# Two passes over the expert stage's order of work, two sums moved to VectorE, and the token mean read from PSUM

## The edit

In the expert phase: `g_ok` and the logits go by halves of two tiles instead of chunks of four; outputs 12 to 15 move from ahead of `routing` into it; outputs, next pair's `x3`, biases, squares and deviation change places in the queues; ScalarE takes the square root and the exponential before the next pair's gates 2 and 3; the second copy of the dense weights is written by VectorE with a broadcast source instead of by ScalarE; GpSimd's second `halve` waits for `ex_ok`, the end of the routing; `msq` and `lm` read the accumulator `raw` instead of `mean`, with `rsum` scaled by 1/D; and the sum over the router's weights goes behind the gate computation. In the attention phase the last chunks' sums (`is_drained`) go from GpSimd to VectorE. In the feed-forward phase the first `take` comes ahead of the passages' loop.

```diff
+        def is_drained(it, k):
+            return it is ITS and k >= AFTER_F
...
             def inverse_sums(it, k):
-                if g is None:
+                if g is None or is_drained(it, k):
                     return
...
+                    if is_drained(it, k):
+                        dve.wait_ge(i_mm, g - 1)
+                        last_sum(zf[(k - AFTER_I) % 2][:, 0:2, :], pe_, ze_mul, ze_sum, g)
                     products(bz[:], vf[(k - AFTER_I) % 2], po_, zo_mul)
+                    if is_drained(it, k):
+                        last_sum(zf[(k - AFTER_I) % 2][:, 2:4, :], po_, zo_mul, zo_sum, g)
...
-                if o <= 12 or is_last(i):
+                if (o <= 12 or is_last(i)) and not (first(i) and o == 0):
                     take(i, s, o)
...
             mask_step(0, 0, 0, GT)
+            take(0, 0, 0)
...
# gpsimd
                     halve(i + 1, 0)
+                    pool.wait_ge(ex_ok, 2 * (i + 1))
                     halve(i + 1, 1)
# tensor: the rw_ps sum over rt goes from behind halo_mm to behind back_mm
-            def logits(i, s, c):
-                pe.wait_ge(x3_ok, NH * i + CH * (c + 1))
+            def logits(i, s, h):
+                pe.wait_ge(x3_ok, NH * i + h + 1)
...
-                pe.wait_ge(wd2_ok, i + 1)
+                pe.wait_ge(wd_ok, QT * (i + 1))
...
                 squares(i, 1)
-                logits(i, s, 2)
+                logits(i, s, 4)
                 biases(0, 1, 2)
+                logits(i, s, 5)
+                logits(i, s, 6)
                 biases(3, 4, 5)
-                logits(i, s, 3)
                 if not is_last(i):
                     deviation(i + 1, 1 - s, u + s)
+                logits(i, s, 7)
+                biases(6, 7, 8)
                 squares(i, 2)
-                biases(6, 7, 8)
+                biases(9, 10, 11)
                 squares(i, 3)
-                biases(9, 10, 11, 12, 13, 14, 15)
...
                 mm.then_inc(tr_mm, 1)
+                biases(12, 13, 14, 15)
                 if not is_last(i):
                     logits(i + 1, 1 - s, 0)
                     logits(i + 1, 1 - s, 1)
                     squares(i + 1, 0)
+                    logits(i + 1, 1 - s, 2)
+                    logits(i + 1, 1 - s, 3)
                 weights(i, s)
# scalar
-                g.then_inc(g_ok, 1)
+                    if k % HK == HK - 1:
+                        g.then_inc(g_ok, 1)
...
                 if follows:
-                    gates(i + 1, 1 - s, 2)
                     squares(i + 1, 1 - s, 0)
-                    gates(i + 1, 1 - s, 3)
                 act.wait_ge(var_ok, i + 1)
...
                 if follows:
+                    gates(i + 1, 1 - s, 2)
                     squares(i + 1, 1 - s, 1)
-                act.wait_ge(wd_ok, QT * (i + 1))
-                act.activation(wd[:, :, 1, :], wd[:, :, 0, :], ACT.Copy).then_inc(wd2_ok, 1)
...
+                if follows:
+                    gates(i + 1, 1 - s, 3)
# vector
-                if h % CH == 0:
-                    dve.wait_ge(g_ok, NCH * i + c + 1)
+                dve.wait_ge(g_ok, NH * i + h + 1)
...
-                dve.tensor_tensor(msq[:], mean[:], mean[:], ALU.mult).then_inc(step_ok, 1)
+                dve.scalar_tensor_tensor(msq[:], raw[:, :, E], 1.0 / D, mean[:], ALU.mult, ALU.mult).then_inc(step_ok, 1)
...
-                dve.tensor_tensor(lm[:], bc(mean), row(rsum), ALU.mult).then_inc(step_ok, 1)
+                dve.tensor_tensor(lm[:], raw[:, :, E:E + 1].broadcast_to([P, QT, E]), row(rsum), ALU.mult).then_inc(step_ok, 1)
...
+                outputs(12, 13)
                 if not is_last(i):
                     x3(i + 1, 1 - s, u + s, 2)
+                outputs(14, 15)
...
-                    dve.scalar_tensor_tensor(wd[:, q, 0, :], sc[:, q, :], top[:, q, TOP - 1:TOP], sc[:, q, :], ALU.is_ge, ALU.mult).then_inc(wd_ok, 1)
+                    twice = sc[:, q, :].unsqueeze(1).broadcast_to([P, 2, E])
+                    dve.scalar_tensor_tensor(wd[:, q, :, :], twice, top[:, q, TOP - 1:TOP], twice, ALU.is_ge, ALU.mult).then_inc(wd_ok, 1)
...
                 x3(i, s, u, 7)
-                outputs(3, 4, 5, 6)
+                outputs(3, 4, 5)
                 ahead(0)
-                outputs(7, 8, 9)
+                outputs(6, 7, 8)
                 ahead(1)
...
-                outputs(10, 11, 12, 13, 14, 15)
-                routing(i, s, u)
+                outputs(9, 10, 11)
+                routing(i, s, u, outputs)
```

More of the change, by code:

```diff
@@ L630, in products, with last_sum @@
                 dve.tensor_tensor(out[:, 2:4, :], src, spectrum[:, 1:3, :], ALU.mult).then_inc(mul, 1)
+            def last_sum(out, products, mul, added, g):
+                v = products[:].rearrange("p (c w) n -> p c w n", w=2)
+                dve.wait_ge(mul, 2 * (g + 1))
+                dve.tensor_tensor(out, v[:, :, 0, :], v[:, :, 1, :], ALU.add).then_inc(added, 1)
             def variance(it, k):
@@ L1984, in gates_and_experts_phase @@
         (k_in, k_set, rsum_mm, rsum_ok, g_ok, dev_mm, u_ok, x3_ok, sq_ok, half_ok, sq0_mm, lg_mm, lg_ok, tr_mm, step_ok, var_ok, std_ok, arg_ok, exp_ok, wd_ok,
-         wd2_ok, wt_mm, both_ok, low_ok, wds_ok, rw_ok, ex_ok, ex_mm, e_hi_ok, e_lo_ok, ab_mm, a1_ok, prod_ok, bias_mm, out_ok) = map(sem, (
+         wt_mm, both_ok, low_ok, wds_ok, rw_ok, ex_ok, ex_mm, e_hi_ok, e_lo_ok, ab_mm, a1_ok, prod_ok, bias_mm, out_ok) = map(sem, (
              "k3_in", "k3_set", "rsum_mm", "rsum_ok", "g3_ok", "dev3_mm", "u3_ok", "x3_ok", "sq3_ok", "sq3_half", "sq0_mm", "lg_mm", "lg_ok", "tr_mm", "step_ok", "var4_ok", "std4_ok", "arg_ok", "exp_ok", "wd_ok",
-             "wd2_ok", "wt3_mm", "w_both_ok", "w_low_ok", "wds_ok", "rw_ok", "c_parts_ok", "c_parts_mm", "e_hi_ok", "e_lo_ok", "ab_mm", "a1_ok", "prod_ok", "bias_mm", "out_ok"))
+             "wt3_mm", "w_both_ok", "w_low_ok", "wds_ok", "rw_ok", "c_parts_ok", "c_parts_mm", "e_hi_ok", "e_lo_ok", "ab_mm", "a1_ok", "prod_ok", "bias_mm", "out_ok"))
         (shift_in, fy_ok, y_mm, y_ok, halo_mm, halo_ok, tap_ok, sum_ok, mu_mm, mu_ok, cen_ok, zsq_ok, zvar_mm, zstd_ok,
@@ L2117, in _ @@
             pe.matmul(halo[:, 1, :, :], shift[:, 1, :], y[:, :, PAD:2 * PAD], start=True, stop=True).then_inc(halo_mm, 1)
[L2118 to L2121, removed]
             pe.wait_ge(s3_in[0], 16)
@@ L2132, in _ @@
             mm.then_inc(back_mm, 1)
+            pe.wait_ge(k_in, 64)
+            for k in range(KT):
+                mm = pe.matmul(rw_ps[:, 0:E], ones[:], rt[:, k, 0:E], start=k == 0, stop=k == KT - 1)
+            mm.then_inc(rsum_mm, 1)
             def deviation(i, s, u):
@@ L2154, in bias @@
                 pe.matmul(po[(KT * s + k) % RING][:], e_lo[:, k * P:(k + 1) * P], w_hi[s][:], start=False, stop=True).then_inc(bias_mm, 1)
-            def logits(i, s, c):
-                pe.wait_ge(x3_ok, NH * i + CH * (c + 1))
-                if c == 0 and least(i, 1):
+            def logits(i, s, h):
+                pe.wait_ge(x3_ok, NH * i + h + 1)
+                if h == 0 and least(i, 1):
                     pe.wait_ge(lg_ok, i)
-                for k in range(c * CK, (c + 1) * CK):
+                for k in range(h * HK, (h + 1) * HK):
                     pe.matmul(lw[0:A, :], rt[:, k, :], xr[s][:, k, :], start=k == 0, stop=False)
@@ L2225, in _ @@
             logits(0, 0, 1)
+            logits(0, 0, 2)
             squares(0, 0)
+            logits(0, 0, 3)
             pairs(pe, pair, tail)
@@ L2233, in _ @@
             act.activation(y[:, :, PAD:PAD + W], yt, ACT.Copy).then_inc(y_ok, 1)
-            act.wait_ge(rsum_mm, 1)
-            act.activation(rsum[:], rw_ps[:, 0:E], ACT.Copy).then_inc(rsum_ok, 1)
             for c in range(2):
@@ L2273, in pair @@
                     gates(i + 1, 1 - s, 1)
+                if not least(i, 1):
+                    act.wait_ge(k_in, 64)
+                    act.activation(e_hi[:], eb, ACT.Copy, scale=B_UP).then_inc(e_hi_ok, 1)
                 act.wait_ge(lg_mm, i + 1)
@@ L2277, in pair @@
                 act.activation(lgs[:], lw[0:A, :], ACT.Copy).then_inc(lg_ok, 1)
-                if not least(i, 1):
-                    act.wait_ge(k_in, 64)
-                    act.activation(e_hi[:], eb, ACT.Copy, scale=B_UP).then_inc(e_hi_ok, 1)
                 if follows:
-                    gates(i + 1, 1 - s, 2)
                     squares(i + 1, 1 - s, 0)
-                    gates(i + 1, 1 - s, 3)
                 act.wait_ge(var_ok, i + 1)
@@ L2308, in _ @@
                 gates(0, 0, c)
+                if c == 1:
+                    act.wait_ge(rsum_mm, 1)
+                    act.activation(rsum[:], rw_ps[:, 0:E], ACT.Copy, scale=1.0 / D).then_inc(rsum_ok, 1)
                 if c >= 2:
@@ L2386, in low_weights, with routing @@
                 dve.scalar_tensor_tensor(w_both[s][E:P, :], rw_ps[E:P, :], W_UP, w_both[s][E:P, :], ALU.mult, ALU.subtract).then_inc(low_ok, 1)
-            def routing(i, s, u):
```

(1 more changed line is left out.)

## What the kernel has to compute

```python
x = x + autocorrelation(layernorm(x), ctx, ctx)     # FFT correlation, top 11 lags, softmax, shifted sums
x = x + ffn(layernorm(x), W, b, A, B, gate_w, ...)  # linear layer plus a LoRA of the rank the gate picks
x = x + channel_attention(layernorm(x), ctx, ...)   # top-k channel mask, conv, sigmoid gates A_S1, A_S2
# experts, on h = layernorm(x):
logits = h @ router_weight.T + router_bias          # 64 experts
scores = softmax(logits);  topk_w, idx = top_k(scores, 8)
w_dense = scatter(topk_w at idx)                    # T x 64, zero elsewhere
x = x + h * topk_w.sum(-1) + w_dense @ expert_bias
```

## The kernel as it stood

| | |
|---|---|
| time of the profiled execution | 3329.48 us |
| its span | 3327.7 us |
| PE, DVE, ACT, POOL busy | 90%, 83%, 68%, 48% of the span |
| granted TensorE clock, mean | 0.96 |
| first and last VectorE work of the expert phase | 2886.67 us, 3322.02 us |
| GpSimd sum of two products, 128x1024 f32 (`zf`, L275) | 2365 ns |
| VectorE product, 128x1024 f32 (L629) | 1224 ns |

### One profiled run, no edit

How to read it: one execution, slowest core, us unless ns; L and a number is a source line. 1 busy time by engine, 2 the same in 40 slices (tenths; PEclk the granted TensorE clock), 3 DMA queues, 4 the chain that set the end, 5 groups by cost and what they waited for, 6 DMA issues and landing times. The chain is left out here.

```text
span 3327.7 us, 46695 instructions
## 1 busy us (share of the span) xinstructions
PE 2989.0 (90%) x12946; PEld 1599.5 (48%) x12946; DVE 2748.3 (83%) x7148; ACT 2262.8 (68%) x5947; POOL 1588.3 (48%) x1165
## 2 busy tenths in 40 slices
PE   5999999999999997999999999999999999367786
PEld 3666666666666663444444444444444444222222
DVE  4999999999999995667978788796978878568776
ACT  6788888887878753655767667586666746376662
POOL 5898998999989872001112122211212120035665
PEclk8999999999999998999999999999999999578997
DMA  5555555455654435353736447473644645425543
GB/s 195 180 155 173 166 160 176 157 171 170 183 180 155 144 95 166 108 174 100 216 119 174 159 135 213 128 202 112 198 149 150 184 127 128 154 92 205 220 170 153
DMA packets 272038, 532.17 MB, mean 160 GB/s; under 512 B 32664, under 2 KB 132760, under 8 KB 248992
## 3 DMA queue, kind: packets, MB, share of 16 engines
q1 hardware_dynamic: 245600, 422.17, 40.6%
q10 hardware_dynamic: 15168, 71.34, 7.4%
q0 software_dynamic: 11008, 35.66, 3.1%
HBM read 401.07 MB, written 128.02 MB: 159 GB/s over the span
## 5 line engine op out<-in xcount | busy, mean ns | idle before, releaser
L1040 PE MATMUL acc<-xh,wq 128*128 128x512 f16 x4096 | 1204.7, 381 | 47.3 <-DVE x_first L1702 17.4
L1040 PE MATMUL acc<-xl,wq 128*128 128x512 f16 x2048 | 758.3, 380 | 0.0
L1268 ACT ACTIVATE unused<-c_first,minus_guess 128x256 bf16<-128x256 f32 x1024 | 505.2, 494 | 283.2 <-DVE minus_guess L1576 222.6
L1040 PEld LDWEIGHTS acc<-xh,wq 128*128 128x128 f16 x4096 | 400.1, 98 | 532.8 <-DVE x_first L1702 22.6
L969 POOL DMA_DIRECT2D c_first<-ctx_pairs x120 | 66.4, 554 | 865.5 <-DVE mk L1627 855.0
L1040 PEld LDWEIGHTS acc<-xl,wq 128*128 128x128 f16 x2048 | 200.8, 98 | 242.8 <-issue 1.9
L435 PEld LDWEIGHTS bu<-m_iz,zf 128*128 128x128 f32 x2048 | 281.4, 193 | 51.8 <-issue 38.0
L435 PE MATMUL bu<-m_iz,zf 128*128 128x128 f32 (+2 forms) x2048 | 295.8, 303 | 6.5 <-POOL zf L275 6.5
L454 PE MATMUL bx<-m_ic,pf 128*128 128x256 f32 x1024 | 239.8, 388 | 36.8 <-POOL pf L339 36.8
L454 PEld LDWEIGHTS bx<-m_ic,pf 128*128 128x128 f32 x1024 | 191.9, 192 | 72.6 <-POOL pf L339 48.5
L2161 PE MATMUL lw<-x,rt 128*66 128x512 f32 x256 | 142.6, 710 | 71.5 <-DVE x L2373 71.5
(11 more groups left out here) (354 smaller groups left out, 7043.5 us busy)
## 6 DMA issues: line engine op xcount, KB each, us to landing
wq<-w_split SPq DMA_DIRECT2D x512, 256.0 KB, 3.3
c_first<-ctx SPq DMA_DIRECT2D x64, 512.0 KB, 6.6
xt<-xT SPq DMA_DIRECT2D x64, 512.0 KB, 6.3
x_pairs<-xo SPq DMA_DIRECT2D x64, 512.0 KB, 3.3
c_first<-ctx_pairs POOLq DMA_DIRECT2D x128, 256.0 KB, 4.8
x<-xn_pairs SPq DMA_DIRECT2D x32, 1024.0 KB, 6.9
out_pairs<-ost SPq DMA_DIRECT2D x32, 1024.0 KB, 4.8
x_first<-x SPq DMA_DIRECT2D x15, 2048.0 KB, 7.6
```

Of the source, the lines that this page charges most:

```text
L1040: return pe.matmul(acc[b][:], ws[(WQ * o + k // CK) % WR][:, k % CK, a, :], x[:, k, :], start=start, stop=False)
L1268: act.activation(signs[:, u // 2, t] if n == COUNTS - 1 else unused[u % 2][:], ct[k % CR][:, t], ACT.Sign, bias=guess[q % 2][:, u:u + 1], ...
```

## Measured

Change in run time: -2.3%.

The changed kernel takes 3250.73 us, the median of four runs (3249.05 to 3251.55), against 3329.17 us of the kernel before measured beside it; the ratio is 0.9765, with a 95% interval of 0.9753 to 0.9777.

The account below looks back on a forecast made before the run. No engine was taken as full in the expert phase, VectorE nearest. Pairs 38, phase start 9 and attention drain 2 us sum to 49 us, so 3279 us; predicted 3280 us, 8 in 10 between 3266 and 3298 us.

Parts of the forecast that it names:

- VectorE waits at output 6: Expert phase, each pair: biases 6 to 8 queue behind logits, deviation and squares; reordering removes nearly all of 7.8 us.
- About 2 us of new waits: Expert phase, each pair: longer routing nearer GpSimd's products and later squares 2 give some back, leaving 5.5 us, 38 over seven.
- The mean's product, the square and the removed ScalarE copy: Expert phase: these changed operations lie in gaps, so they were counted as nothing.
- GpSimd's held halving: Expert phase: it feeds TensorE's first squares, delaying logits and biases; could cost 7.8 us gained plus 2 per pair, 3332 us.
- ScalarE's order was given 4 us: Expert phase's start: VectorE waits 5.41 us for the square root behind two chunks of gates; 4 us counted as gain.
- The phase's start: Start of the expert phase: VectorE's waits for mean, deviation and square root shrink by 3, 2 and 4 us: 9 us.
- The mean gave 3.2 us: Expert phase's start: VectorE waits 3.88 us for a mean queued behind the router sum; 3 us counted as gain.
- The deviation: Expert phase's start: VectorE waits 7.28 us for it; 2 us counted as gain.
- the drain: Attention's end: last sums cost VectorE some 1.2 us where GpSimd takes 2.4; about 2 us gained.
- the early take: Feed-forward phase: the first take moved ahead of the passages' loop; counted as nothing.

## Afterwards

### Why the prediction was wrong

The main cause of the 78 us is the interval between pairs in the expert phase. It fell from 47.8 to 38.8 us, because VectorE, which nearly fills it, lost its waits for TensorE (33.7 us over five intervals before the outputs, 2.4 us before `w_both`, the transposed weights' low part) and the time for which its operations stood behind GpSimd's (7.3 us in `wd`, the dense weights, and 1.2 us in `msq`, the square of the token mean). At least three parts of the change do it together. Put back or taken out of the changed kernel (3250.7 us), each costs more than a third of the whole gain: with TensorE's and VectorE's order put back the kernel took 3280.9 us, with ScalarE's order put back 3280.8 us, without GpSimd's wait for the routing's end 3290.2 us. These costs add up to more than the whole gain, so the parts depend on each other. The new order of TensorE and VectorE set alone on the kernel before gives 21.5 us, GpSimd's wait set alone 2.9 us; ScalarE's order was not run alone.

The prediction said faster, by 49 us, and was 29 us short. Step by step:

- VectorE waits at output 6 for biases that stand behind logits and squares, and the new order removes nearly all of 7.8 us a pair: right. The wait fell from 7.6 to 0.9 us a pair, that for `w_both` from 0.5 us to nothing, and with the new order alone on the kernel before both waits for TensorE are gone as well.
- About 2 us of new waits leave 5.5 us per pair, 38 us over seven intervals: this step failed. No new wait beyond the 0.9 us came; GpSimd's products ended late by 0.8 us of it. The term should have been 9 us a pair: 54 us over six intervals, less 1 us in the last.
- The mean's product, the square and the removed ScalarE copy count as nothing, and nothing was counted for operations that stand behind GpSimd: this failed as well, and it hid a mechanism. Over five pairs before the change the four `wd` operations took 706 ns on average, where MAX8 over as many inputs took 228 ns; one in each pair stood 2012 ns beside GpSimd's halving of the squares, and holding that halving back frees it (281 ns on average with GpSimd's wait alone). `msq` and `lm` (the mean times the router sum) were nearly clear of GpSimd before (392 and 416 ns), but only because the routing came late. With the new order alone they took 846 and 2451 ns. Reading the accumulator in PSUM was thus no great saving against the kernel before; by these rows it keeps 2.7 us a pair from being lost under the new order, which no run of the changed kernel without it confirms.
- GpSimd's held halving costs time, which was the strongest way to a slower kernel: this was wrong in direction. The wait is a guard worth 39 us in the changed kernel. Without it, three operations of 128x4 elements took 2.32, 2.26 and 2.27 us in each pair, each behind one GpSimd instruction, and the interval was 5.7 us longer. Alone on the kernel before it was worth 3 us by the medians, with an interval that ends at no difference and no gain in the expert phase's trace, because VectorE then waits longer for the accumulators (8.9 instead of 7.6 us a pair) and for `w_both`.
- ScalarE's order was given 4 us, for the first pair alone, since the other pairs showed no wait for the square root. Its worth in the changed kernel is 30 us. Putting four outputs into the routing removed the slack that had hidden ten us of gates and squares ahead of the square root: VectorE's routing began 8.5 us behind ScalarE's copy of the logits before, and 1.6 us behind it with the new order. With ScalarE's old order the square root came 4.2 us late in each steady pair, and 6.3 us in the first.
- The phase's start was put at 9 us and gave 16. The mean gave 3.2 us, as said. The deviation, for which 2 us were counted, gave nothing (7.28 and 7.36 us). Finer gates gave 2.0 us at the first x3, and the first pair's routing up to its transposed weights 11.3 us instead of 4: besides the 5.4 us of the square root, the transposes no longer stood behind eight logits at the lower clock.
- Ahead of the expert phase 2 us were counted, all for the drain. The kernel with these parts alone took 8.2 us less. The drain gives about 2 us, as said; the early take, counted as nothing, gives about 5 us: over the profiles of five kernels with both edits and three without, the feed-forward phase begins 2.3 us earlier and its last tile is finished 7.2 us earlier, and the take is the only edit in between. How one take moved ahead gains that much was not followed up.

The granted clock rose in the pairs as well: TensorE's mean was 0.89 of full speed there before and 0.99 after. Eight logits that took 6.64 us behind a wait of 4.6 us before take 3.60 us now, behind work without a gap. In the kernels between, the clock went with the interval (0.91 at 44 us, 0.93 at 42.5 and 42.7 us). How much of the interval the clock gives, and how much of the clock the shorter interval, was not measured.

Why GpSimd and VectorE hold each other up: in these traces every VectorE operation of the expert phase seen to stand had both inputs in SBUF, or was `c_hi`, the rounding of 128x4 sums to 16 bits, with its one input and its output in SBUF. `output`, with one input in PSUM, took 681 to 683 ns whether GpSimd ran or not, and `lm` and `msq` took 411 and 161 ns once one input was the accumulator. The Trainium skill, page "SBUF — State Buffer", section "Who interferes with whom", says that VectorE shares one pair of SBUF ports with GpSimd, that an instruction with two SBUF inputs takes its second input through the shared read port, and that the pair is an exclusive lock held for the whole instruction; the traces agree, with 2.26 to 2.32 us for an operation of 0.16 us, as long as one GpSimd instruction of 2.3 us. For `c_hi` the Trainium skill, page "VectorE: DVE Perf Modes", section "What auto-detection actually checks", says that the mode 2×_2P is taken if a single source and the destination are in SBUF and their outermost dimensions longer than one are both even or equal, and its section "Mode 2×_2P — use both read ports for one tensor" that this mode uses both read ports; 2.27 us instead of 0.17 us agrees with it.

### What to carry to other kernels

When a new order removes one engine's long wait, look for what that wait was hiding: here a late square root (4.2 us a pair) and small operations that now meet GpSimd (2.7 us a pair beside the products, 5.7 us a pair where the halving is not held back). The new order gave 21.5 us by itself, and 78 us with these mended and the rest of the change. A group whose mean is far above that of its neighbours of like size should be opened to its minimum and maximum before it is costed, as here one instruction in four was standing behind another engine. Where small VectorE operations on a serial path stand behind GpSimd, let them read one operand from PSUM where it is there anyway, or hold GpSimd's long instructions until they are through; the second was worth 39 us here, the first was not run by itself.

### What was not expected of the hardware

- A run of short VectorE operations beside a run of long GpSimd instructions does not pay once. Three operations in a row each stood for one whole GpSimd instruction (2.32, 2.26, 2.27 us), so that a string of four-element operations lasted 6.85 us while GpSimd's instructions followed each other without a gap.
- The loss does not scale with the VectorE operation: 128x4 elements (0.16 us) and 128x64 elements (0.27 us) both stood about until the GpSimd instruction ended, and took 2.3 and 2.0 us.
- Writing 128x128 elements instead of 128x64 cost `wd` 346 instead of 272 ns, so the doubled output adds 4 x 0.07 = 0.3 us a pair on VectorE, in place of ScalarE's copy of 0.42 us and the handover to it and back.
